# Distance products of a graph layer on two groups of 32 partitions, issued in pairs

## The chip, the cores and the metric

One Trainium2 chip, one of its cores. The metric is the device time of the whole program in microseconds (us), the median of several runs.

## The reference, cut to what matters

A graph layer and a gated feed-forward layer with a top-k choice of rows, over 8 batches of 1024 nodes with 128 features. The part that the change touches is the distance matrix of the graph layer:

```python
s = x @ w_se.T + b_se                     # 1024 x 3 per batch
sq = jnp.sum(s * s, axis=-1)
dist = sq[:, :, None] + sq[:, None, :] - 2.0 * jnp.einsum('bnd,bmd->bnm', s, s)
A = jnp.exp(-dist) * mask                 # mask is the adjacency input
msg = jax.nn.relu(x @ w_msg.T + b_msg)
x_nmp = jnp.einsum('bnm,bmd->bnd', A, msg)
# x_conv: two 1-D convolutions (1 and 17 taps) with batch norm; then a GRU cell
# over concat(x_conv, x_nmp), a residual, a layer norm, the top-k feed-forward
```

## The kernel before

Each engine has a program written out by hand, and semaphores order them; within an engine everything runs in program order. `over_batches` runs `step(b, q, first, last)` for the 8 batches, then `ffn_step` for the 8 feed-forward blocks. Features stand on the partitions (128) and the 1024 nodes of a batch in two halves of 512.

TensorE's step is: `conv1`, `embedding`, `messages`, `conv_common` (its end raises g1_ps), `conv_even` with `state_back` of the batch before inside it, `conv_odd`, `adjacency`, then the gates of the GRU. Nearly all of these are products of 128x128 weights with 512 columns; those of `three` (lines 1164 to 1166) split each operand into a high and a low part.

`adjacency` works through NU = 16 units u = (t, h): t is a tile of 128 rows of the 1024x1024 matrix, h a half of its columns. `front(b, u)` makes one distance product into bank D0 or D1 (line 1261) and transposes four 128x128 blocks of the adjacency into M0 or M1 (line 1265). ScalarE takes the exponential of the bank (`exps`, line 662), VectorE multiplies it by the transposed adjacency (`weigh`, line 955), and three units later TensorE multiplies the result into the messages (line 1285, two records each, called N here). The fronts of units 0, 1 and 2 run early, inside `conv_odd`, ahead of its taps 3, 5 and 7 (`EARLY`). Two banks and two buffers are in use for each step: the product of unit u waits for the exponential of u - 2, the transposes of u for the weighing of u - 2.

The distance product needs U and V, matrices of 128 partitions. Every three rows of s stand several times on the partitions: high and low parts of s at partitions 0 and 32 (with -2 in V), squares and ones at 64 and 96; all others are zero. The product runs over all 128 partitions. To build them, ScalarE's `embed` writes wk from the bank of `embedding`: `Identity` for partitions 0 to 63 (line 591), `Square` for 64 to 127 (line 593), and copies wk to sH, the high part (line 598). VectorE's `distance_lo` makes the low part sL (line 918). ScalarE's `common_part` waits for g1_ps and writes G1 (line 621); `distance_hi` writes U and V from sH with a mask as scale and another as bias (lines 606, 608); VectorE's `distance_operands` adds sL by masks (lines 925, 926). Masks come from `constants`, rows of weights and biases from `rows_of_embedding`.

VectorE runs `state_to_nodes` (line 933) and `moments2` (line 806) of the batch before between `distance_lo` and `distance_operands`. In b = 2 to 6 it carries three `rank` steps (lines 980 to 983) between weighings 1 and 6; in the last batch one rank stands ahead of `moments2` and two behind `distance_operands`. On POOL `residual` (line 530) waits for G1 and for sL, and `statistics2`, `row_numbers`, `products`, `base_rows` come after it. ScalarE runs `normalise2` (line 651) after the exponentials of units 1, 2, 3 and 5, and `conv_hi` after 4 and 6.

Of the kernel before, what the change touches and what calls it, by code (L numbers as in the profile page):

```python
# [39 lines left out]
S = 3  # L40
# [12 lines left out]


C_ID, C_TRI, C_MASK = 0, P, 2 * P
U_HI, U_LO, U_ONE, V_HI, V_LO, V_ONE = range(6)
N_CONST = 2 * P + 6


def constants():  # L60

    c = np.zeros((P, N_CONST), np.float32)
    c[:, C_ID:C_ID + P] = np.eye(P)
    c[:, C_TRI:C_TRI + P] = np.tril(np.ones((P, P)), -1)
    m = c[:, C_MASK:]
    for j in range(2):
        for i in range(S):
            r = S * j + i

            m[0 + r, U_HI] = 1  # L70
            m[32 + r, U_LO] = 1
            for q in (0, 32):
                m[q + r, V_HI if j == 0 else V_LO] = -2

            m[64 + r, U_HI if j == 0 else U_LO] = 1
            m[64 + r, V_ONE] = 1
            m[96 + r, U_ONE] = 1
            m[96 + r, V_HI if j == 0 else V_LO] = 1
    return c


# [3 lines left out]
V_WR = V_MSG + D  # L85
N_LOADED = V_WR + D

V_SC1, V_SC2, V_SH1, V_SH2, V_T1, V_T2, V_GB, V_NHB, V_EXP = (
    N_LOADED + k for k in (0, 1, 2, 3, 4, 5, 6, 8, 9))
N_VEC = V_EXP + T  # L90


# [6 lines left out]
def rows_of_embedding(a):  # L99

    r = np.zeros((P,) + a.shape[1:], a.dtype)
    for q in range(4):
        for j in range(2):
            r[32 * q + S * j:32 * q + S * (j + 1)] = a
    return r


# [20 lines left out]
def build(nc, x, adj, vectors, weights, conv2_w, const, out):  # L128
    ctx = ExitStack()
    with ctx:  # L130
        def sb(name, shape, dt=F32):
            return ctx.enter_context(nc.sbuf_tensor(name, shape, dt))
# [4 lines left out]
        def sem(name):  # L137
            return ctx.enter_context(nc.semaphore(name))
# [9 lines left out]
        def mask(k):  # L148
            return cst[:, C_MASK + k:C_MASK + k + 1]

        vec = sb("vec", [P, N_VEC])
        def col(k, n=1):
            return vec[:, k:k + n]
# [35 lines left out]
        xc = ef[:, :, PH:PH + HALF]  # L189
        nmH, nmL = sH, sL  # L190
        msgF = sb("msgF", [P, T, D])
        tr = sb("tr", [P, NH, HALF])
        tz = sb("tz", [P, NH, HALF])
        ga = sb("ga", [P, NH, HALF])
# [28 lines left out]
        ridx = sb("ridx", [P, 2, T], U32)  # L223
        sel = [nc.dram_tensor(f"sel{b}", (HALF, ROW), F32).ap() for b in range(B)]

        N_PARAM = 10
        T0_TAPS, T0_FREE = N_W // N, -(-(N_W + (K2 + KO) * D) // N)

        D0, D1 = bank("D0"), bank("D1")
# [19 lines left out]
        ef_ok, efH_ok, efL_ok = sem("ef_ok"), sem("efH_ok"), sem("efL_ok")  # L249
        g1_ps, g1_ok, pre_ok, y2_ok = sem("g1_ps"), sem("g1_ok"), sem("pre_ok"), sem("y2_ok")  # L250
        s_ps, s_ok, sH_ok, sL_ok = sem("s_ps"), sem("s_ok"), sem("sH_ok"), sem("sL_ok")
        UV0_ok, UV_ok = sem("UV0_ok"), sem("UV_ok")
        m_ps, mb_ok, msg_ok = sem("m_ps"), sem("mb_ok"), sem("msg_ok")

# [30 lines left out]
        def wait(eng, s, b, per, k):  # L285

            v = b * per + k
            if not isinstance(v, int) or v > 0:
                eng.wait_ge(s, v)
# [17 lines left out]
        def half(h):  # L307
            return slice(h * HALF, (h + 1) * HALF)
# [259 lines left out]
        def _(act):  # L568
# [16 lines left out]
            def embed(b):  # L585

                for h in range(NH):
                    wait(act, s_ps, b, NH, h + 1)
                    if h == 0:
                        wait(act, xcL_ok, b - 1, 2, 2)  # L590
                    nc.scalar.activation(wk[0:64, half(h)], Mb[h][0:64, :], ACT.Identity,
                                         bias=vec[0:64, V_BSE:V_BSE + 1]).then_inc(s_ok, 1)
                    nc.scalar.activation(wk[64:P, half(h)], Mb[h][64:P, :], ACT.Square,
                                         bias=vec[64:P, V_BSE:V_BSE + 1]).then_inc(s_ok, 1)

                for h in range(NH):
                    wait(act, s_ok, b, 2 * NH, 2 * h + 2)
                    nc.scalar.activation(sH[:, half(h)], wk[:, half(h)], ACT.Copy).then_inc(sH_ok, 1)

            def distance_hi(b):  # L600

                wait(act, d_ps, b - 1, NU, NU)
                for h in range(NH):
                    hs = half(h)
                    wait(act, sH_ok, b, NH, h + 1)
                    nc.scalar.activation(U[:, hs], f32(sH[:, hs]), ACT.Identity, bias=mask(U_ONE),
                                         scale=mask(U_HI)).then_inc(UV0_ok, 1)
                    nc.scalar.activation(V[:, hs], f32(sH[:, hs]), ACT.Identity, bias=mask(V_ONE),
                                         scale=mask(V_HI)).then_inc(UV0_ok, 1)
# [7 lines left out]
            def common_part(b):  # L617

                wait(act, g1_ps, b, 1, 1)
                wait(act, e_ok, b - 1, NH, 1)  # L620
                nc.scalar.activation(G1, C0[:, :], ACT.Identity, bias=col(V_SH2), scale=col(V_SC2)).then_inc(g1_ok, 1)
# [11 lines left out]
            def normalise(b):  # L633

                wait(act, rstd_ok, b, 1, 1)
                for t in range(T):
                    i = nc.scalar.activation(xn[:, t, :], xall[:, b % NX, t, :], ACT.Identity,
                                             bias=nmr[:, t:t + 1], scale=rstd[:, t:t + 1])
                    if t % TH == TH - 1:
                        i.then_inc(xn_ok, 1)  # L640
# [79 lines left out]
            def step(b, q, first, last):  # L720
                relu_conv1(b)
                if not first:
                    candidate(b - 1, 1)
                hi_of_differences(b)
                if first:
                    act.wait_ge(w2_in, 16)
                    hi_of_weights(3)
                embed(b)
                common_part(b)
                distance_hi(b)  # L730
                relu_msg(b)
                if not last:
                    normalise(b + 1)
                exps(b)
                if not last:
                    copy_xT(b + 1, 1 - q)
                hi_of_nmp(b)
                gates(b, 0)
                candidate(b, 0)
                gates(b, 1)  # L740
# [49 lines left out]
        def _(dve):  # L790
# [49 lines left out]
            def parameters():  # L840

                dve.wait_ge(vec_in, 16)
                dve.wait_ge(prep_pool, 5)
                small(TT(col(V_SC1), col(V_G1), col(V_T1), ALU.mult), False)
                small(TT(col(V_SC2), col(V_G2), col(V_T2), ALU.mult))

                small(TT(col(V_T1), col(V_M1), col(V_SC1), ALU.mult), False)
                small(TT(col(V_T2), col(V_M2), col(V_SC2), ALU.mult))
                small(TT(col(V_SH1), col(V_B1), col(V_T1), ALU.subtract), False)
                small(TT(col(V_SH2), col(V_B2), col(V_T2), ALU.subtract), False)  # L850

                small(TT(col(V_GB, 2), col(V_BIH, 2), col(V_BHH, 2), ALU.add))
                small(TS(col(V_GB, 2), col(V_GB, 2), 0.5, None, ALU.mult), False)
                small(TS(col(V_NHB), col(V_BHH + 2), 0.5, None, ALU.mult), False)
                assert n_dve == N_PARAM

            def lo_of_weights(n):
# [48 lines left out]
            def add_msg_bias(b):  # L906
                for h in range(NH):
                    wait(dve, m_ps, b, NH, h + 1)
                    if h == 0:
                        wait(dve, nm_ps, b - 1, NU, NU)  # L910
                    TT(msgF[:, h * TH:(h + 1) * TH, :], Db[h][:, :].rearrange("p (t d) -> p t d", t=TH),
                       bmsg.unsqueeze(1).broadcast_to([P, TH, D]), ALU.add).then_inc(mb_ok, 1)

            def distance_lo(b):
                for h in range(NH):
# [93 lines left out]
            def step(b, q, first, last):  # L1009
# [10 lines left out]
                else:  # L1020
                    blend(b - 1, 1)
                lo_of_differences(b)
                distance_lo(b)
                if not first:
                    state_to_nodes(b - 1, Nb)
# [133 lines left out]
        def _(pe):  # L1159
# [87 lines left out]
            def front(b, u):  # L1247


                t, h = divmod(u, NH)  # L1250
                if u == 0:
                    wait(pe, UV_ok, b, 2 * NH, 2 * NH)
                    if b == 0:
                        pe.wait_ge(adj0_in, 48)
                    else:
                        wait(pe, adj_in, b, 16, 0)
                    wait(pe, msg_ok, b, NH, NH)
                    wait(pe, s_ok, b, 2 * NH, 2 * NH)
                if u >= NH:
                    wait(pe, exp_ok, b, NU, u + 1 - NH)  # L1260
                MM(Db[h][:, :], U[:, t * P:(t + 1) * P], V[:, half(h)], start=True, stop=True).then_inc(d_ps, 1)  # L1261
                if u >= NH:
                    wait(pe, A_ok, b, NU, u + 1 - NH)
                for k in range(TH):
                    i = TR(Mb[h][:, k * P:(k + 1) * P], adjb[:, h * TH + k, t * P:(t + 1) * P], ident)  # L1265
                i.then_inc(k_ps, 1)
# [184 lines left out]
```

## Time and profile before

| what | value |
| --- | --- |
| median of 3 runs | 605.76 us (604.7 to 606.81) |
| profiled execution | 605.97 us, span 603.9 us |
| TensorE matmul busy | 567.5 us, 94% of the span, 2592 instructions |
| VectorE busy | 427.6 us, 71% |
| ScalarE busy | 340.1 us, 56% |
| POOL busy | 279.2 us, 46% |
| distance products | 128 instructions |

The time is that of the whole program; the span runs from the first to the last instruction. Busy time of TensorE is modelled: consecutive products overlap in the records, so what a product costs is read from the distance between starts, not from its record. Two timelines of different engines have one clock, so that a wait on one is found as an end on another.

### The profile page before, as it was taken

Reading aid. Unit: us, or ns where it says so; the run is one execution under the profiler, and the core shown is the slowest. Engines: PE = TensorE matmul, PEld = TensorE weight load, DVE = VectorE, ACT = ScalarE, POOL = GpSimd, SP = SyncE. Lnnn points to the kernel's source line nnn. Section 1 sums busy time; section 2 is a strip of 40 time slices with the busy share of each in tenths; the row PEclk is TensorE's granted clock in tenths of the full one; section 3 lists DMA queues with packets and bytes.
Section 4 is the critical chain, followed back from the end, with each engine's and each line's share of the span. In section 5 each row is a group of like instructions: output and inputs, shape, how many; then the busy total and the mean of one; then the engine's idle time right before and its main releaser. Section 6 shows DMA issues by size and latency. Waiting matters only on the chain.

```text
span 603.9 us, 8067 instructions
## 1 busy us (share of the span) xinstructions
PE 567.5 (94%) x2592; PEld 413.0 (68%) x2592; DVE 427.6 (71%) x1009; ACT 340.1 (56%) x590; POOL 279.2 (46%) x326
## 2 busy tenths in 40 slices
PE   3999999999999999999999999999999999799970
PEld 2776787678866886688667876787678866566530
DVE  5855366678696869588869877887777868688420
ACT  3864477546754676458645864477546563365530
POOL 2700065305653483429260928074613562267773
PEclk9999999999999999999999999999999999899995
DMA  8530700270017100730055002700170017013120
GB/s 291 219 92 2 278 1 0 71 278 2 1 51 270 63 2 4 233 148 2 1 150 235 0 1 66 283 2 0 57 293 1 1 49 231 2 40 110 57 84 26
DMA packets 34393, 55.78 MB, mean 92 GB/s; under 512 B 2338, under 2 KB 23861, under 8 KB 34224
## 3 DMA queue, kind: packets, MB, share of 16 engines
q1 hardware_dynamic: 30256, 48.95, 23.2%
q0 software_dynamic: 4096, 6.33, 3.1%
q8 instruction: 20, 0.33, 0.2%
q14 instruction: 21, 0.17, 0.1%
HBM read 44.74 MB, written 14.75 MB: 99 GB/s over the span
## 4 chain that ended last, share of the span: by engine, by line
PE 87%; DVE 6%; issue 2%; POOL 1%; ACT 1%; DMA 1%; POOLq 0%; DVEq 0%
PE N L1285 17%; PE C L1164 11%; PE C L1165 10%; PE C L1166 10%; PE M L1265 9%; PE D L1261 5%; PE N L1378 3%; PE M L1165 2%; PE M L1166 2%; PE M L1164 2%; PE D L1197 2%; PE D L1164 2%; PE D L1165 2%; PE D L1166 2%; PE D L1173 1%
## 5 line engine op out<-in xcount | busy, mean ns | idle before, releaser
L662 ACT ACTIVATE tr<-D 128x512 f32<-128x512 f32 x128 | 76.4, 597 | 104.5 <-PE D L1261 96.8
L1265 PEld LDWEIGHTS M<-cst,adjb 128*128 128x128 f32 x512 | 62.9, 140 | 40.6 <-issue 20.3
L1261 PE MATMUL D<-V,U 128*128 128x512 f32 x128 | 88.8, 694 | 0.0
L452 POOL TENSOR_TENSOR ga<-xT,gn 128x512 f32<-128x512 f32 x16 | 20.7, 1292 | 143.3 <-ACT gn L704 143.3
L955 DVE TENSOR_TENSOR tz<-tr,M 128x512 f32<-128x512 f32 x64 | 43.6, 684 | 52.0 <-ACT tr L662 51.3
L1265 PE MATMUL M<-cst,adjb 128*128 128x128 f32 x512 | 77.2, 273 | 1.9 <-DVE ga L955 1.9
L499 POOL DMA_INDIRECT sel<-R,ridx x64 | 64.1, 1001 | 20.2 <-issue 16.7
L1285 PE MATMUL N<-tz,msgF 128*128 128x512 f32 x128 | 64.2, 593 | 0.0
L1285 PE MATMUL N<-ga,msgF 128*128 128x512 f32 x128 | 64.2, 593 | 0.0
L955 DVE TENSOR_TENSOR ga<-tr,M 128x512 f32<-128x512 f32 x64 | 43.7, 682 | 21.6 <-ACT tr L662 21.5
L1164 PE MATMUL C<-ef,wc 128*128 128x512 f32 x136 | 56.1, 412 | 0.0
L1165 PE MATMUL C<-ef,wc 128*128 128x512 f32 x136 | 53.7, 394 | 0.0
L1166 PE MATMUL C<-ef,wc 128*128 128x512 f32 x136 | 53.6, 394 | 0.0
L982 DVE TENSOR_SCALAR_CACHE_REDUCE junk<-W,R 128x1024 bf16<-128x1024 f32 (+3 forms) x64 | 51.6, 807 | 1.4 <-ACT W L631 1.4
L460 POOL TENSOR_TENSOR W<-R,vec 128x512 f32<-128x512 f32 x14 | 16.3, 1185 | 71.2 <-DVE junk L983 54.1
L980 DVE TENSOR_SCALAR_CACHE_REDUCE junk<-W,R 128x128 bf16<-128x128 f32 (+6 forms) x56 | 41.4, 738 | 0.0
L1261 PEld LDWEIGHTS D<-V,U 128*128 128x128 f32 x128 | 24.3, 190 | 24.4 <-ACT tr L662 21.3
L510 POOL DMA_INDIRECT out<-xn,adjb x32 | 32.0, 1001 | 11.3 <-issue 8.8
L520 POOL TENSOR_TENSOR junk<-hab 128x512 f32<-128x512 f32 x8 | 10.6, 1320 | 48.2 <-ACT hab L573 48.2
L1164 PE MATMUL C<-bH,wc 128*128 128x512 f32 x72 | 29.3, 407 | 0.8 <-DVE bL L881 0.7
L1166 PEld LDWEIGHTS C<-ef,wc 128*128 128x128 f32 x136 | 25.6, 188 | 5.9
L1165 PEld LDWEIGHTS C<-ef,wc 128*128 128x128 f32 x136 | 25.7, 189 | 4.7
(223 smaller groups left out, 1401.6 us busy)
## 6 DMA issues: line engine op xcount, KB each, us to landing
adjb<-in_adj SPq DMA_DIRECT2D x7, 4096.0 KB, 13.3
adjb<-sel SPq DMA_DIRECT2D x8, 516.0 KB, 5.3
out<-R SPq DMA_DIRECT2D x8, 512.0 KB, 3.5
xall<-in_x SPq DMA_DIRECT2D x7, 512.0 KB, 5.6
adjb<-in_adj SPq DMA_DIRECT2D x2, 1024.0 KB, 8.0
adjb<-in_adj SPq DMA_DIRECT2D x1, 2048.0 KB, 7.8
adjb<-in_conv_w SPq DMA_DIRECT2D x1, 1088.0 KB, 7.5
sel<-R,ridx POOLq DMA_INDIRECT x64
```

Of the source, the lines that this page charges most:

```text
L499: nc.gpsimd.indirect_dma_start(sel[b], bass.IndirectOffsetOnAxis(ap=ridx[:, q, t:t + 1], axis=0), R[:, q, t, :], None, bounds_check=KEEP - ...
L510: nc.gpsimd.indirect_dma_start(out_rows, bass.IndirectOffsetOnAxis(ap=at, axis=0), O[:, p, c, :], None, bounds_check=B * N - 1, oob_is_err ...
L662: nc.scalar.activation(E[:, u % NE, :], Db[u % NH][:, :], ACT.Exp, scale=-1.0).then_inc(exp_ok, 1)
L955: TT(A[u % NA], E[:, u % NE, :], Mb[u % NH][:, :], ALU.mult).then_inc(A_ok, 1)
L980: TS(junk[:, k, 0:t * P], W[:, 0:t * P], w, None, ALU.is_ge, ALU.add, accum_out=acc[:, 0, t:t + 1])
L982: TS(junk[:, k, t * P:N], W[:, t * P:], w, None, ALU.is_gt, ALU.add, accum_out=acc[:, 1, t:t + 1])
L1164: MM(out_, wgt(0), hi, start=start, stop=False)
L1165: MM(out_, wgt(0), lo, start=False, stop=False)
L1166: return MM(out_, wgt(1), hi, start=False, stop=stop)
L1261: MM(Db[h][:, :], U[:, t * P:(t + 1) * P], V[:, half(h)], start=True, stop=True).then_inc(d_ps, 1)
L1265: i = TR(Mb[h][:, k * P:(k + 1) * P], adjb[:, h * TH + k, t * P:(t + 1) * P], ident)
L1285: MM(Nb[h][:, :], msgF[:, t, :], A[v % NA], start=t == 0, stop=t == T - 1).then_inc(nm_ps, 1)
```

## The change

`constants` and `rows_of_embedding` lay out the 24 rows of U and V (high, low, squares, ones, for both parts j) within one group of 32 partitions, and repeat this group at partitions 0, 32, 64 and 96. `embed` writes wk over all 128 partitions with `Identity`, and a second activation writes sqf (the buffer of xn, free at that time): on the rows of squares a copy of the same value, on all others one. VectorE's new `squares` multiplies wk by sqf. The copies to sH are a function of their own, `embed_hi`, behind `common_part`. `normalise` waits for `squares` of the batch before. In `front`, the even unit issues both products of its row tile, the first on partitions 0 to 31 into D0, the second on partitions 32 to 63 into D1; it waits for the exponential of u - 1. The odd unit only transposes.

```diff
+QR = 32
+GR = 2 * S
@@ constants: the masks
-            m[0 + r, U_HI] = 1
-            m[32 + r, U_LO] = 1
...
+    for z in range(0, P, QR):
+        m[z + 2 * GR:z + 4 * GR, SQ_ON], m[z + 2 * GR:z + 4 * GR, SQ_OFF] = 1, 0
+        for j in range(2):
+            r = slice(z + S * j, z + S * (j + 1))
...
+            m[rows(0), U_HI] = 1
+            m[rows(1), U_LO] = 1
...
@@ build
+        sqf = xn[:, :, :].rearrange("p t d -> p (t d)")
@@ embed
-                    nc.scalar.activation(wk[0:64, half(h)], Mb[h][0:64, :], ACT.Identity,
-                                         bias=vec[0:64, V_BSE:V_BSE + 1]).then_inc(s_ok, 1)
-                    nc.scalar.activation(wk[64:P, half(h)], Mb[h][64:P, :], ACT.Square,
-                                         bias=vec[64:P, V_BSE:V_BSE + 1]).then_inc(s_ok, 1)
-
-                for h in range(NH):
-                    wait(act, s_ok, b, 2 * NH, 2 * h + 2)
+                    nc.scalar.activation(wk[:, half(h)], Mb[h][:, :], ACT.Identity,
+                                         bias=col(V_BSE)).then_inc(s_ok, 1)
+                    nc.scalar.activation(sqf[:, half(h)], Mb[h][:, :], ACT.Identity, bias=col(V_SQB),
+                                         scale=mask(SQ_ON)).then_inc(s_ok, 1)
+
+            def embed_hi(b):
+
+                for h in range(NH):
+                    wait(act, sq_ok, b, NH, h + 1)
                     nc.scalar.activation(sH[:, half(h)], wk[:, half(h)], ACT.Copy).then_inc(sH_ok, 1)
@@ normalise
                 wait(act, rstd_ok, b, 1, 1)
+                wait(act, sq_ok, b - 1, NH, NH)
@@ ScalarE, step
                 embed(b)
                 common_part(b)
+                embed_hi(b)
                 distance_hi(b)
@@ parameters
+                dve.wait_ge(cst_in, 16)
+                small(STT(col(V_SQB), col(V_BSE), mask(SQ_ON), mask(SQ_OFF), ALU.mult, ALU.add), False)
@@ VectorE
+            def squares(b):
+
+                for h in range(NH):
+                    wait(dve, s_ok, b, 2 * NH, 2 * h + 2)
+                    TT(wk[:, half(h)], wk[:, half(h)], sqf[:, half(h)], ALU.mult).then_inc(sq_ok, 1)
@@ VectorE, step
                 lo_of_differences(b)
+                squares(b)
                 distance_lo(b)
@@ front
-                if u >= NH:
-                    wait(pe, exp_ok, b, NU, u + 1 - NH)
-                MM(Db[h][:, :], U[:, t * P:(t + 1) * P], V[:, half(h)], start=True, stop=True).then_inc(d_ps, 1)
+                if h == 0:
+                    wait(pe, exp_ok, b, NU, u)
+                    for z in range(NH):
+                        rows = slice(QR * z, QR * (z + 1))
+                        MM(Db[z][:, :], U[rows, t * P:(t + 1) * P], V[rows, half(z)], start=True,
+                           stop=True).then_inc(d_ps, 1)
```

## Rows read from the trace of the kernel before

**Rows 1.** Page, the chain that ended last, by engine

```profile
PE 87%; DVE 6%; issue 2%; POOL 1%; ACT 1%; DMA 1%; POOLq 0%; DVEq 0%
```

**Rows 2.** Timeline, TensorE: start us, us, engine line op out<-in xcount [idle before <-releaser]

```profile
167.29 0.60 PE L1265 MATMUL M<-cst,adjb 128*128 128x128 f32 x4
167.72 1.02 PE L1285 MATMUL N<-tz,msgF 128*128 128x512 f32 x2
168.19 0.79 PE L1261 MATMUL D<-V,U 128*128 128x512 f32 x1
168.82 0.60 PE L1265 MATMUL M<-cst,adjb 128*128 128x128 f32 x4
```

**Rows 3.** Timeline, TensorE, the first distance product of b = 2 among the taps

```profile
160.06 0.40 PE L1261 MATMUL D<-V,U 128*128 128x512 f32 x1
160.29 0.60 PE L1265 MATMUL M<-cst,adjb 128*128 128x128 f32 x4
```

**Rows 4.** Timeline, TensorE's weight loads (PEld), same stretch as rows 2

```profile
168.16 0.19 PEld L1261 LDWEIGHTS D<-V,U 128*128 128x128 f32 x1 [0.24 <-ACT tr L662]
168.59 0.48 PEld L1265 LDWEIGHTS M<-cst,adjb 128*128 128x128 f32 x3 [0.24 <-issue]
```

**Rows 5.** Timeline, TensorE, units 8 and 9 of b = 2

```profile
173.94 0.66 PE L1265 MATMUL M<-cst,adjb 128*128 128x128 f32 x4 [0.38 <-DVE ga L955]
174.43 1.02 PE L1285 MATMUL N<-tz,msgF 128*128 128x512 f32 x2
...
175.61 0.66 PE L1265 MATMUL M<-cst,adjb 128*128 128x128 f32 x4
```

**Rows 6.** Timeline, VectorE, weighings 1, 6 and 7 of b = 2

```profile
163.17 0.69 DVE L955 TENSOR_TENSOR tz<-tr,M 128x512 f32<-128x512 f32 x1 [1.36 <-ACT tr L662]
...
173.21 0.67 DVE L955 TENSOR_TENSOR ga<-tr,M 128x512 f32<-128x512 f32 x1
...
174.88 0.67 DVE L955 TENSOR_TENSOR ga<-tr,M 128x512 f32<-128x512 f32 x1
```

**Rows 7.** Timeline, ScalarE, from the last embedding activation of b = 2

```profile
148.16 0.69 ACT L593 ACTIVATE wk<-M,vec 64x512 f32<-64x512 f32 x1
148.87 1.15 ACT L598 ACTIVATE sH<-wk 128x512 fp32r<-128x512 f32 x2
150.99 0.78 ACT L621 ACTIVATE tz<-C,vec 128x512 f32<-128x512 f32 x1 [0.97 <-PE C L1166]
151.67 0.80 ACT L606 ACTIVATE U<-sH,cst 128x512 fp32r<-128x512 f32 x1
...
160.49 0.60 ACT L662 ACTIVATE tr<-D 128x512 f32<-128x512 f32 x1 [1.77 <-PE D L1261]
...
163.03 0.87 ACT L651 ACTIVATE R<-xall,nmr,rstd 128x128 f32<-128x128 f32 x2
```

**Rows 8.** Timeline, VectorE, low part to last update of V, b = 2

```profile
149.54 1.30 DVE L918 TENSOR_TENSOR sL<-wk,sH 128x512 fp32r<-128x512 f32 x2
152.12 1.28 DVE L933 TENSOR_TENSOR xall<-xall,N 128x512 f32<-128x512 f32 x2 [1.28 <-PE N L1236]
...
157.27 0.74 DVE L926 SCALAR_TENSOR_TENSOR V<-sL,cst,V 128x512 fp32r<-128x512 f32 x1
```

**Rows 9.** Timelines, ScalarE, VectorE and TensorE, last batch

```profile
468.03 0.78 ACT L621 ACTIVATE tz<-C,vec 128x512 f32<-128x512 f32 x1 [0.96 <-PE C L1166]
...
469.17 1.28 DVE L933 TENSOR_TENSOR xall<-xall,N 128x512 f32<-128x512 f32 x2 [1.29 <-PE N L1236]
...
475.51 0.74 DVE L926 SCALAR_TENSOR_TENSOR V<-sL,cst,V 128x512 fp32r<-128x512 f32 x1
...
480.70 1.27 DVE L955 TENSOR_TENSOR tz<-tr,M 128x512 f32<-128x512 f32 x2
...
477.09 0.40 PE L1261 MATMUL D<-V,U 128*128 128x512 f32 x1
...
481.43 0.66 PE L1265 MATMUL M<-cst,adjb 128*128 128x128 f32 x4
```

More of the change, by code:

```diff
@@ L55 @@
 C_ID, C_TRI, C_MASK = 0, P, 2 * P
-U_HI, U_LO, U_ONE, V_HI, V_LO, V_ONE = range(6)
-N_CONST = 2 * P + 6
+U_HI, U_LO, U_ONE, V_HI, V_LO, V_ONE, SQ_ON, SQ_OFF = range(8)
+N_CONST = 2 * P + 8
+QR = 32
+GR = 2 * S
 def constants():
@@ L65, in constants, with rows @@
     m = c[:, C_MASK:]
-    for j in range(2):
-        for i in range(S):
-            r = S * j + i
-            m[0 + r, U_HI] = 1
-            m[32 + r, U_LO] = 1
[L72 to L78, printed above, removed]
+    m[:, SQ_OFF] = 1
+    for z in range(0, P, QR):
+        m[z + 2 * GR:z + 4 * GR, SQ_ON], m[z + 2 * GR:z + 4 * GR, SQ_OFF] = 1, 0
+        for j in range(2):
+            r = slice(z + S * j, z + S * (j + 1))
+            def rows(k):
+                return slice(r.start + GR * k, r.stop + GR * k)
+            m[rows(0), U_HI] = 1
+            m[rows(1), U_LO] = 1
+            for k in (0, 1):
+                m[rows(k), V_HI if j == 0 else V_LO] = -2
+            m[rows(2), U_HI if j == 0 else U_LO] = 1
+            m[rows(2), V_ONE] = 1
+            m[rows(3), U_ONE] = 1
+            m[rows(3), V_HI if j == 0 else V_LO] = 1
     return c
@@ L86 @@
 N_LOADED = V_WR + D
-V_SC1, V_SC2, V_SH1, V_SH2, V_T1, V_T2, V_GB, V_NHB, V_EXP = (
-    N_LOADED + k for k in (0, 1, 2, 3, 4, 5, 6, 8, 9))
+V_SC1, V_SC2, V_SH1, V_SH2, V_T1, V_T2, V_GB, V_NHB, V_SQB, V_EXP = (
+    N_LOADED + k for k in (0, 1, 2, 3, 4, 5, 6, 8, 9, 10))
 N_VEC = V_EXP + T
@@ L101, in rows_of_embedding @@
     r = np.zeros((P,) + a.shape[1:], a.dtype)
-    for q in range(4):
-        for j in range(2):
-            r[32 * q + S * j:32 * q + S * (j + 1)] = a
+    for z in range(0, P, QR):
+        for j in range(2 * 4):
+            r[z + S * j:z + S * (j + 1)] = a
     return r
@@ L224, in build @@
         sel = [nc.dram_tensor(f"sel{b}", (HALF, ROW), F32).ap() for b in range(B)]
-        N_PARAM = 10
+        N_PARAM = 11
         T0_TAPS, T0_FREE = N_W // N, -(-(N_W + (K2 + KO) * D) // N)
@@ L251, in build @@
         s_ps, s_ok, sH_ok, sL_ok = sem("s_ps"), sem("s_ok"), sem("sH_ok"), sem("sL_ok")
+        sq_ok = sem("sq_ok")
         UV0_ok, UV_ok = sem("UV0_ok"), sem("UV_ok")
```

## The prediction

> **What bounds the kernel now.** I read four views, in this order. The chain of waits of the page puts 87% of the chain that ended last on TensorE [rows 1], so time is won or lost where TensorE's own stream gets shorter or longer. The timeline of TensorE in the adjacency loop shows how tightly that stream is packed. From one group of four transposes to the next (167.29 to 168.82) pass 1.53 us [rows 2]: 0.43 for the transposes, then 1.10 for the message product N and one distance product D together. D's record is 0.79 long and begins while N still streams, so its own share must come from elsewhere: among convolution taps, where nothing blurs it, D starts at 160.06 and the next work at 160.29, which is 0.23 [rows 3]. That leaves 0.87 for N, and 0.43 + 0.87 + 0.23 is the whole 1.53: no idle time, and D is paid in full, 16 times a batch. The timeline of the weight loads shows one load running ahead: D's at 168.16 while N streams, the transposes' at 168.59 when D has its turn [rows 4].
>
> The loop isn't packed everywhere. In the batches that carry three ranks inside the loop (b = 2 to 6), transposes 8 start only at 173.94, on "DVE ga", and transposes 9 at 175.61 [rows 5], each just after a weighing on VectorE ends (173.21 + 0.67 = 173.88; 174.88 + 0.67 = 175.55), and between 163.17 and there VectorE's listing has no gap [rows 6]. So in five of eight batches VectorE sets the pace up to row tile 4, TensorE behind it.
>
> **The pair.** Now a row tile pays 2 x 0.23 = 0.46 for its two products. Afterwards they stand back to back on two groups of 32 partitions. No row shows two products in the array at once, so the price has two ends. Below: both stream together and the pair costs one, 0.23. Above: they don't overlap, 0.46, and both changes from a full-height product to one of 32 rows and back empty the pipeline. The nearest rows for that are D's record of 0.40 against its share of 0.23 [rows 3], a tail of 0.17, and the transposes after a stop, 0.49 to the next product instead of 0.43 [rows 2, 5], 0.06; so 0.46 + 2 x 0.23 = 0.92. My value: the second product's weights are loaded when the first one streams, as the one load ahead suggests [rows 4], and a load takes at most what one transpose takes with its load, 0.43 / 4 = 0.11 [rows 2]; then 0.11 + 0.23 = 0.34. Changing between transposes and products costs nothing visible in the 1.53, and I take the new change to be of that kind. So a pair saves g = 0.46 - 0.34 = 0.12 us (from +0.23 down to -0.46).
> By the Trainium skill (TensorE: Matmul & The Clock Gate, The mechanism) products on different row groups start about 4 ns apart; no run here shows it yet. By that the pair would cost about 0.24 and the sum below would give 598.1.
>
> **Embedding chain, ScalarE.** Four activations of 64 partitions at 0.69 each become four of 128 partitions: the exponential of 128x512 from the same kind of bank takes 0.60 [rows 7], so no change. The two copies to sH now wait for the square (squares on VectorE, two products of 128x512) and stand behind common_part. The squares fit where sL stood, 149.54 for 1.30 us [rows 8], and are done at 150.84, before G1 even starts at 150.99 [rows 7]: hidden. The copies, 1.15 us, now follow G1 and push the U and V activations, relu and normalise by as much; the first exponential waited 1.77 for its product at 160.49 [rows 7], which covers it.
>
> **Embedding chain, VectorE.** sL waits for the first copy: 150.99 + 0.68 + 0.60 = 152.27, then two of 0.65 until 153.57. Behind it queue state_to_nodes (now at 152.12), moments2 and the four U and V updates, the last of which ends at 157.27 + 0.74 = 158.01 [rows 8]. All move by 153.57 - 152.12 = 1.45, to 159.46. The weights of D 0 are loaded 0.19 [rows 4] before 160.06 [rows 3], at 159.87, so 0.4 us are left: cost nothing in b = 1 to 6, covered by the taps between. If that cover went, each 0.1 us would cost 0.6 in six batches. Batch 0 has neither state_to_nodes nor moments2 and is further off. On POOL, residual waits for sL, and statistics2, row_numbers, products and base_rows queue behind it: 1.4 later. normalise2, which needs statistics2, starts at 163.03 now [rows 7]; it keeps about that place, since the exponential ahead of it comes earlier.
>
> **Last batch.** There a rank stands between state_to_nodes and moments2, and two more ranks stand between the last V update and the first weighing. G1 at 468.03 gives sL's end at 468.03 + 0.68 + 0.60 + 1.30 = 470.61 instead of state_to_nodes at 469.17: 1.44 later. V is ready at 475.51 + 0.74 + 1.44 = 477.69 where D 0 stood at 477.09, and the first weighing moves from 480.70 to 482.14. Transposes 2 already waited for that weighing (481.43 after 480.70 + 0.64), so they move by 1.44 whatever the first two pairs save [rows 9]. Cost 1.4 us, and six pairs left to save.
>
> **The wait of a pair.** A pair waits for the exponential just before it, not for the one before that; behind this wait on TensorE queue the transposes, N, and so VectorE. Tightest is pair (4,5): after the start of pair (2,3) ScalarE needs 0.43 to begin [rows 3, 7], an exponential of 0.60, a normalise2 of 0.87 and a second exponential of 0.60 [rows 7], together 2.50. TensorE gets there after 0.34 + 0.43 + 3 x 0.23 + 0.43 + 0.87 = 2.76. Hidden by 0.26.
>
> **Sum.** In b = 0 and 1, with no ranks in the loop, all eight pairs count: 16 g. In b = 2 to 6 VectorE gates transposes 8 and 9; its run begins with weighing 1 at 163.17, which now waits for transposes 1 instead of exponential 1 and can start 0 to 0.35 earlier; I take 0.2, since exponential 3, two steps on, gains less. Then the three pairs (10,11), (12,13), (14,15) count in full: 5 x (0.2 + 3 g). Last batch: 6 g - 1.4. Together 37 g + 1.0 - 1.4 = 37 g - 0.4 us; with g = 0.12 that is 4.0. The profiled execution took 605.97 us, of which 603.9 is the span; 605.97 - 4.0 = 602.0, and since the median of the runs is 0.2 lower, **601.8 us**.
>
> **Rivals.**
> Full overlap: the pair costs 0.23 to 0.28. g = 0.22 gives 37 x 0.22 - 0.4 = 7.7, 598.1 us. For it: two groups share no rows and write two banks. Against: only one weight load runs ahead in [rows 4].
> No overlap: the two are issued together but stream one after the other, g about 0, and the change doesn't do what it says; the early start of VectorE and the last batch cancel: 606 us. For it: no row shows overlap.
> Emptying the pipeline, the case on the other side: before each pair and after it TensorE lets everything in flight finish. With overlap the pair costs 0.23 + 2 x 0.17 = 0.57 without the reload and 0.23 + 2 x 0.23 = 0.69 with it, so g = -0.11 to -0.23. In b = 2 to 6 the present stall (0.38 before transposes 8, and 0.08 at transposes 9, which stand 1.18 after N instead of 1.10 [rows 2, 5]) absorbs part of the first five pairs. At -0.11: 16 x 0.11 = 1.8; 6 x 0.11 + 1.4 = 2.1; 5 x (5 x 0.11 - 0.46 + 3 x 0.11) = 2.1; in all 6.0, 611.8 us. At -0.23: 3.7 + 2.8 + 5 x (1.15 - 0.46 + 0.69) = 6.9, in all 13.4, 619 us. It decides as soon as a pair costs over 0.45. For it: every pair stands between full-height work on both sides. Against: the free change between transposes and products.
> The Trainium skill (TensorEngine Tiling (Array Packing), Key Properties) says that changing the tiling mode, not just the tile, drains TensorE. No row of this kernel shows such a change; by that rule the time would lie between 612 and 619.
> Operands late: the chain of 1.45 us on VectorE comes out over 0.4 longer, each 0.1 beyond that costing 0.6; 0.6 us longer, say, takes back 1.2.
>
> **How the numbers follow.** Forecast (pair 0.29 to 0.41): 0.30. Full overlap: 0.20. No overlap or a drain that eats just what the overlap wins: 0.17. Emptying the pipeline: 0.31. Operands late by enough to lose: 0.02. About 0.3%, 1.8 us, is what a measurement of this kernel can tell from no change; so faster 0.50, same 0.17, slower 0.33. The range, 598 to 614, reaches from full overlap into the drain and leaves out its dearer half; the forecast's own is 600 to 604.
>
> **What would show it.** The distance between the two D of a pair in the timeline (0.11 in my value, near 0 for full overlap, 0.23 for none); from N to the transposes over a pair 0.87 + 0.34, against 0.87 + 0.6 and more for a drain, with idle time or late weight loads on both sides; from one pair to the next 2.94 against 3.06 now. In b = 2 to 6 transposes 8 and 9 still follow VectorE, with a longer stall. In the last batch D 0 follows "DVE V". I'd be wrong if D 0 waits for V in b = 1 to 6, or if a pair waits for the exponential.

## The result, and the profile after

The changed kernel took 614.06 us (612.73 to 614.84, 6 runs) against 605.76 before: slower, ratio 1.0132, interval 1.0115 to 1.0148. The profiled execution took 612.82 us with a span of 610.7; before it was 605.97 and 603.9.

The page, head and part 1:

```profile
span 610.7 us, 8091 instructions
PE 574.7 (94%) x2592; PEld 396.1 (65%) x2592; DVE 435.4 (71%) x1026; ACT 333.0 (55%) x590; POOL 281.2 (46%) x326
```

TensorE is busy 7 us longer, as many as the span grew, with the same 2592 products. The loop shows where. This is TensorE's timeline over one pair of b = 2, to be laid beside [rows 2]:

```profile
171.03 0.60 PE L1290 MATMUL M<-cst,adjb 128*128 128x128 f32 x4
171.47 1.02 PE L1310 MATMUL N<-ga,msgF 128*128 128x512 f32 x2
172.42 0.50 PE L1285 MATMUL D<-V,U 32*128 32x512 f32 x2
172.85 0.65 PE L1290 MATMUL M<-cst,adjb 128*128 128x128 f32 x4
173.34 1.02 PE L1310 MATMUL N<-ga,msgF 128*128 128x512 f32 x2
174.20 0.60 PE L1290 MATMUL M<-cst,adjb 128*128 128x128 f32 x4
```

and its weight loads, to be laid beside [rows 4]:

```profile
171.36 0.30 PEld L1310 LDWEIGHTS N<-ga,msgF 128*128 128x128 f32 x2
...
172.42 0.18 PEld L1285 LDWEIGHTS D<-V,U 32*128 32x128 f32 x2 [0.76 <-issue]
172.84 0.42 PEld L1290 LDWEIGHTS M<-cst,adjb 128*128 128x128 f32 x4 [0.24 <-issue]
```

Both products of the pair stand in one row, x2, 0.50 long, as long as the record of one alone (the run with one product a stay, below): they stream together. But no load runs ahead across the change of division any more. Before, D's weights were loaded while N streamed; now the load starts at 172.42, 0.95 after N, whose share is 0.86 (173.34 to 174.20). That is 0.09 of waiting ahead of the pair. The transposes' load starts 0.43 after the pair, where one product streams for 0.23. The 0.20 between is the pair's own load, 0.11, which nothing hides now (it is "bare"), and 0.09 of waiting behind the pair; the run with the operands alone, below, tells the two apart. And from these transposes to the next N pass 0.49 instead of 0.44: 0.05, their first load being bare too. I call the time from the wait ahead to the bare load behind a stay in the narrow division. It costs 0.09 + 0.43 + 0.05 = 0.57 us, where the two products cost 0.46 before. "issue" in the brackets says that the engine waited for nothing that the profile shows, so for no semaphore.

The first pair among the taps, beside [rows 3], and units 8 and 9, beside [rows 5], on TensorE's timeline:

```profile
161.66 0.40 PE L1188 MATMUL C<-ef,wc 128*128 128x512 f32 x1
161.99 0.50 PE L1285 MATMUL D<-V,U 32*128 32x512 f32 x2
162.42 0.66 PE L1290 MATMUL M<-cst,adjb 128*128 128x128 f32 x4
...
176.02 0.65 PE L1290 MATMUL M<-cst,adjb 128*128 128x128 f32 x4
...
177.71 0.66 PE L1290 MATMUL M<-cst,adjb 128*128 128x128 f32 x4 [0.17 <-DVE ga L976]
```

From the last tap to the pair pass 0.33 where taps follow each other at 0.23: 0.10 again. Transposes 8 no longer wait for VectorE at all, as TensorE now comes late by itself; only transposes 9 still do.

ScalarE's timeline of the embedding chain, b = 2, beside [rows 7]:

```profile
152.84 0.78 ACT L632 ACTIVATE tz<-C,vec 128x512 f32<-128x512 f32 x1 [2.35 <-PE C L1188]
153.51 1.14 ACT L609 ACTIVATE sH<-wk 128x512 fp32r<-128x512 f32 x2
...
162.51 1.09 ACT L674 ACTIVATE tr<-D 128x512 f32<-128x512 f32 x2 [0.90 <-PE D L1285]
164.15 0.88 ACT L663 ACTIVATE R<-xall,nmr,rstd 128x128 f32<-128x128 f32 x2 [0.55 <-POOL nmr L450]
```

VectorE's of the same chain, beside [rows 8]:

```profile
151.37 1.29 DVE L933 TENSOR_TENSOR wk<-wk,xn 128x512 f32<-128x512 f32 x2
154.17 1.30 DVE L939 TENSOR_TENSOR sL<-wk,sH 128x512 fp32r<-128x512 f32 x2 [1.51 <-ACT sH L609]
155.39 1.27 DVE L954 TENSOR_TENSOR xall<-xall,N 128x512 f32<-128x512 f32 x2
...
160.24 0.74 DVE L947 SCALAR_TENSOR_TENSOR V<-sL,cst,V 128x512 fp32r<-128x512 f32 x1
```

V is ready at 160.98, 1.0 ahead of the pair at 161.99, and the first exponential still idles 0.90 for its product. The last batch, beside [rows 9], on VectorE's timeline:

```profile
481.86 0.74 DVE L947 SCALAR_TENSOR_TENSOR V<-sL,cst,V 128x512 fp32r<-128x512 f32 x1
...
486.79 1.27 DVE L976 TENSOR_TENSOR tz<-tr,M 128x512 f32<-128x512 f32 x2
```

and on TensorE's:

```profile
482.65 0.50 PE L1285 MATMUL D<-V,U 32*128 32x512 f32 x2 [0.56 <-DVE V L947]
...
487.52 0.66 PE L1290 MATMUL M<-cst,adjb 128*128 128x128 f32 x4
```

There the pair does wait for V, and transposes 2 for weighing 0.

Read from the starts on TensorE's timelines, the whole comes apart like this (us; the last six columns are experiments, told below; 2 to 6 are one figure because they agree within 0.03):

| stretch | before | after | full-height pair | operands alone | pair alone | four a stay | four, ranks later |
| --- | --- | --- | --- | --- | --- | --- | --- |
| first D to last N, b = 0 | 28.35 | 29.22 | 28.37 | 28.37 | 28.39 | 27.72 | 27.72 |
| b = 1 | 29.22 | 30.10 | 29.23 | 29.22 | 29.23 | 28.56 | 28.58 |
| b = 2 to 6, each | 29.97 | 30.48 | 29.86 | 29.98 | 29.87 | 29.52 | 29.52 |
| b = 7 | 28.41 | 29.42 | 28.70 | 28.93 | 28.35 | 28.37 | 28.02 |
| last N to next first D, b = 1 to 6 | 33.44 | 33.53 | 33.41 | 33.44 | 33.41 | 33.42 | 33.42 |
| the same, b = 7 | 33.43 | 34.16 | 34.12 | 34.15 | 33.42 | 34.11 | 33.42 |
| last N of b = 7 to the end | 98.39 | 98.63 | 98.43 | 99.90 | 98.40 | 98.62 | 99.69 |

After less before: 0.87 + 0.88 + 5 x 0.51 + 1.01 in the loops, 6 x 0.09 + 0.73 ahead of them, 0.24 behind: 6.8 us, which is the difference of the spans.

### The profile page after: what moved, and what is told of

Read it like the earlier page. It is cut to its first block and busy times, and to the rows that moved or that the text cites. A ratio compares the mean times of both kernels' runs of the same rounds, so it can differ in the third digit from the quotient of the medians.

```text
span 610.7 us, 8091 instructions
## 1 busy us (share of the span) xinstructions
PE 574.7 (94%) x2592; PEld 396.1 (65%) x2592; DVE 435.4 (71%) x1026; ACT 333.0 (55%) x590; POOL 281.2 (46%) x326
## 5 line engine op out<-in xcount | busy, mean ns | idle before, releaser
L674 ACT ACTIVATE tr<-D 128x512 f32<-128x512 f32 x128 | 73.6, 594 | 94.0 <-PE D L1285 87.8
L1290 PEld LDWEIGHTS M<-cst,adjb 128*128 128x128 f32 x512 | 58.4, 141 | 45.6 <-issue 33.2
L1290 PE MATMUL M<-cst,adjb 128*128 128x128 f32 x512 | 80.6, 280 | 1.0 <-DVE ga L976 0.8
L1285 PEld LDWEIGHTS D<-V,U 32*128 32x128 f32 x128 | 11.8, 181 | 42.9 <-issue 32.8
L1285 PE MATMUL D<-V,U 32*128 32x512 f32 x128 | 31.9, 494 | 0.6 <-DVE V L947 0.6
```

The source lines that it names most:

```text
L674: nc.scalar.activation(E[:, u % NE, :], Db[u % NH][:, :], ACT.Exp, scale=-1.0).then_inc(exp_ok, 1)
L1285: MM(Db[z][:, :], U[rows, t * P:(t + 1) * P], V[rows, half(z)], start=True, stop=True).then_inc(d_ps, 1)
```

## The experiments

The first four ask what a pair pays for: theory 1 is the emptying of the pipeline around 32-row work, theory 2 the pair's wait and the later operands, and a third is that the two products don't overlap.

**Pairs at full height.** The changed kernel with the masks in the first group alone and

```diff
-                        rows = slice(QR * z, QR * (z + 1))
-                        MM(Db[z][:, :], U[rows, t * P:(t + 1) * P], V[rows, half(z)], start=True,
+                        MM(Db[z][:, :], U[:, t * P:(t + 1) * P], V[:, half(z)], start=True,
```

> Pairs as in the changed kernel, with its waits and its operand chain, but each product over all 128 partitions (the masks are zero outside the first group, so the product is the same). Theory 1, emptying the pipeline around 32-row work costs 0.35 us a pair: gone here, a pair costs 2 x 0.23 = 0.46, and from the first product of a batch to the last message product b = 0 takes 28.4 us as before (29.2 in the changed kernel); the time comes back to 605 to 607 us. Theory 2, the pair's wait for the exponential and the later operands cost the time: they are all still here, so 612 to 614 us.

Measured 606.69 us, ratio to before 1.0016 (1.0003 to 1.0029). TensorE's timeline over a pair:

```profile
169.45 1.02 PE L1309 MATMUL N<-ga,msgF 128*128 128x512 f32 x2
169.91 1.03 PE L1284 MATMUL D<-V,U 128*128 128x512 f32 x2
170.77 0.60 PE L1289 MATMUL M<-cst,adjb 128*128 128x128 f32 x4
```

From N to the transposes pass 1.32, which is 0.86 for N and 0.46 for the pair: the sum without any waiting. All waits and the operand chain are still there, so the 7.4 us between this median and the changed kernel's (6.2 between the spans, 604.5 and 610.7) belong to the division into 32 rows alone. Theory 2 keeps the rest, under 1 us: the span is 0.6 above that of the kernel before.

**Groups of 64 partitions.** As after, but

```diff
-                        rows = slice(QR * z, QR * (z + 1))
+                        rows = slice(2 * QR * z, 2 * QR * (z + 1))
```

with the masks in groups 0 and 2 alone.

> As the changed kernel, but the two groups are of 64 partitions (0 to 63 and 64 to 127). Theory 1: the pipeline is emptied for this division as for the other, and both products overlap: a pair costs 0.58 us, 613 to 614.5 us. Rival: what costs is the small height of 32; then a pair costs 0.46 or less and the time falls under 609 us.

Measured 613.42 us, ratio 1.0129 (1.0109 to 1.0150). TensorE's timeline:

```profile
171.67 1.02 PE L1310 MATMUL N<-ga,msgF 128*128 128x512 f32 x2
172.62 0.50 PE L1285 MATMUL D<-V,U 64*128 64x512 f32 x2
173.05 0.66 PE L1290 MATMUL M<-cst,adjb 128*128 128x128 f32 x4
```

0.95 and 0.43 as with 32 rows. Both divisions cost the same, so the small height of 32 isn't the cause.

**Both on one group.** As after, with `rows = slice(0, QR)` for both products.

> As the changed kernel, but both products of a pair stand on the first group of 32 partitions, so that they can't overlap. Theory 1 (they overlap now, and the 0.43 us from the pair to the transposes are one product and the emptying): the distance grows to 0.65 and 64 pairs cost 64 x 0.22 = 14 us more, 627 to 629 us. Rival (they stream in turn now, and 0.43 is just two products): nothing changes, 613 to 615 us.

Measured 625.65 us, ratio 1.0331 (1.0299 to 1.0364). TensorE's timeline:

```profile
174.08 0.73 PE L1285 MATMUL D<-V,U 32*128 32x512 f32 x2
174.74 0.66 PE L1290 MATMUL M<-cst,adjb 128*128 128x128 f32 x4
```

From the pair to the transposes 0.66 instead of 0.43: one product more. So they do overlap on two groups, and the 0.43 holds one product and 0.20 besides. The total fell 1.4 short of the low end: in b = 2 to 6 the loop grew by 31.94 - 30.48 = 1.46 instead of 8 x 0.23 = 1.84. In the changed kernel VectorE still held these loops up by 0.38 (30.48 against 30.10 in b = 1), and the longer stays swallow that.

**One product a stay.** Operands as after, the order and waits of before, each product on its group; against `front` of the kernel before:

```diff
+                rows = slice(QR * h, QR * (h + 1))
-                MM(Db[h][:, :], U[:, t * P:(t + 1) * P], V[:, half(h)], start=True, stop=True).then_inc(d_ps, 1)
+                MM(Db[h][:, :], U[rows, t * P:(t + 1) * P], V[rows, half(h)], start=True, stop=True).then_inc(d_ps, 1)
```

> Operands as in the changed kernel, but each unit issues its one product on its group of 32, with the wait of the kernel before: 128 stays of one product instead of 64 of two. Theory 1: each stay costs 0.09 + 0.43 + 0.06 = 0.58 us whatever is in it, so each product costs 0.35 more than before: 128 x 0.35 = 45 us, less some 2 that stalls absorb, 646 to 651 us. Rival (the products stream in turn and 0.43 is two of them): a stay of one costs 0.09 + 0.22 + 0.06 = 0.37, 0.14 more than before, 621 to 625 us.

Measured 648.71 us, ratio 1.0712 (1.0683 to 1.0741). TensorE's timeline:

```profile
177.76 0.50 PE L1284 MATMUL D<-V,U 32*128 32x512 f32 x1
178.19 0.66 PE L1288 MATMUL M<-cst,adjb 128*128 128x128 f32 x4
178.68 1.02 PE L1308 MATMUL N<-tz,msgF 128*128 128x512 f32 x2
179.63 0.50 PE L1284 MATMUL D<-V,U 32*128 32x512 f32 x1
```

0.95, 0.43, 0.49: one product in a stay costs what two on different groups do. The price belongs to the stay.

**Operands alone, and the pair alone.** The first has the changed kernel's operands with one full-height product a unit in the old order; the second is the kernel before with

```diff
-                if u >= NH:
-                    wait(pe, exp_ok, b, NU, u + 1 - NH)
-                MM(Db[h][:, :], U[:, t * P:(t + 1) * P], V[:, half(h)], start=True, stop=True).then_inc(d_ps, 1)
+                if h == 0:
+                    wait(pe, exp_ok, b, NU, u)
+                    for z in range(NH):
+                        MM(Db[z][:, :], U[:, t * P:(t + 1) * P], V[:, half(z)], start=True,
+                           stop=True).then_inc(d_ps, 1)
```

> Only the operand part of the change: layout, squares as a product, copies behind common_part; one full-height product a unit in the old order, with the old waits. Theory 1: hidden in b = 0 to 6, costs 1.0 to 1.4 us in the last batch, where the first product waits for V: ratio 1.001 to 1.0025. Theory 2 (the operands cost the time of the change): 609 us or more.

> The kernel before with its own operands, but both full-height products of a row tile issued together, with the pair's wait for the exponential. Theory 1: the wait is hidden; weighing 1 comes earlier and b = 2 to 6 gain about 0.1 us each: 605 to 606 us. Theory 2 (the wait costs): 608 us or more.

Operands alone: 608.63 us, ratio 1.0032 (1.0013 to 1.0051). TensorE's timeline in the last batch:

```profile
477.88 0.50 PE L1283 MATMUL D<-V,U 128*128 128x512 f32 x1 [0.55 <-DVE V L947]
478.22 0.60 PE L1287 MATMUL M<-cst,adjb 128*128 128x128 f32 x4
...
482.75 0.66 PE L1287 MATMUL M<-cst,adjb 128*128 128x128 f32 x4 [0.22 <-DVE tz L976]
```

By the table b = 0 to 6 are as before, and the last batch costs 0.72 + 0.52 = 1.24. The profiled span is longer by more, 2.8, because of 1.5 behind the last N, where TensorE's granted clock stayed low for longer than before (last section). The time alone doesn't decide: 608.63 lies above the end of theory 1's range (607.6) and below the 609 of theory 2. The loops and the stretches between them do, for theory 1.

The first row above also tells the parts of a stay apart. It is a full-height product that VectorE kept waiting, and its load starts only with it, at 477.88, so it is bare too: the record is 0.50 as in a stay, against 0.40 in [rows 3], and the transposes follow after 0.34, which is 0.11 for the load and 0.23 of streaming. There the division doesn't change. The 0.43 of a stay is 0.09 more, and that is the wait behind it.

Pair alone: 605.21 us, ratio 0.9994 (0.9982 to 1.0006): no cost of the wait, and 0.10 gained in each of b = 2 to 6.

**Four products a stay.** If the price belongs to the stay, it pays with four. As after, but units 4 to 7 and 8 to 11 (in the last batch 4 to 7) issue four products at once, on all four groups, into D0, D1, C0 and C1, which are free by then; the other units are full-height pairs. The part with the four products:

```diff
...
+                if quad(b, u):
+                    if u % 4 == 0:
+                        wait(pe, exp_ok, b, NU, u)
+                        wait(pe, y2_ok, b, 2, 2)
+                        for z in range(4):
+                            rows = slice(QR * z, QR * (z + 1))
+                            ts = slice((t + z // 2) * P, (t + z // 2 + 1) * P)
+                            MM(bank_of(b, u + z)[:, :], U[rows, ts], V[rows, half(z % 2)], start=True,
+                               stop=True).then_inc(d_ps, 1)
...
```

> As the changed kernel, but units 4 to 7 and 8 to 11 have their four products in one stay, on four groups of 32 into banks D0, D1, C0, C1 (in the last batch units 4 to 7 alone); all others are full-height pairs (over four copies, so their exponential has the scale -0.25). Theory 1: a stay costs 0.58 us whatever is in it, so four products cost 0.58 instead of 4 x 0.23 = 0.93. b = 0 and 1 gain 0.7 each; in b = 2 to 6, where VectorE gates units 8 and 9, only the two products that leave units 10 and 11 count, 0.46 each, and 0.1 for the earlier weighing; the last batch gains 0.35 and loses the 1.0 of its late operands. In all 1.4 + 2.8 - 0.65 = 3.5 us less than before, 602.5. Rival (no more than two products overlap): a stay of four costs 0.81, the gain falls to 0.24 + 1.6 + 0.5 - 0.9, about 1.5: 604.5 us or more.

Measured 603.63 us, ratio 0.9966 (0.9950 to 0.9981), faster than both kernels. TensorE's timeline, b = 1:

```profile
108.89 1.02 PE L1326 MATMUL N<-tz,msgF 128*128 128x512 f32 x2
109.84 0.50 PE L1295 MATMUL D<-V,U 32*128 32x512 f32 x2
109.85 0.50 PE L1295 MATMUL C<-V,U 32*128 32x512 f32 x2
110.28 0.66 PE L1305 MATMUL M<-cst,adjb 128*128 128x128 f32 x4
110.77 1.02 PE L1326 MATMUL N<-tz,msgF 128*128 128x512 f32 x2
```

0.95, 0.44, 0.49 with four. The time lies between theory 1's 602.5 and the rival's 604.5; the 0.44 from the four products to the next load, as with a single one, decides against the rival. The gains by the table are 0.63 and 0.66 in b = 0 and 1, near the 0.7 expected, and 0.45 in each of b = 2 to 6 instead of 0.56. The last batch came out as expected: 0.04 gained in the loop and 0.68 lost ahead of it, 0.64 lost against 0.65. The shortfall (span 2.6 less, expected 3.5) is mainly in b = 2 to 6, 0.55, behind the last N, 0.23, and ahead of the first D, where 0.22 more passed than before.

**The last batch's ranks later.** The same with ranks 5 and 6 behind distance_operands and rank 7 with its indices behind weighing 3; against the run with four products a stay:

```diff
-                    if last:
-                        rank(b - 2, q, 5)
                     moments2(b - 1)
                 distance_operands(b)
                 if last:
+                    rank(b - 2, q, 5)
                     rank(b - 2, q, 6)
-                    rank(b - 2, q, 7)
-                    indices(b - 2, q, 1)
...
+                    if last and u == 3:
+                        rank(b - 2, q, 7)
+                        indices(b - 2, q, 1)
```

> As the run with four products a stay, and in the last batch the three ranks of VectorE that stood around the operands come later: two behind the last update of V, one behind weighing 3. Theory 1: the first product of the last batch no longer waits for V, transposes 2 not for weighing 0, 1.0 to 1.5 us less than without: 601 to 601.5. Rival (the last batch's delay is made up behind the loop, where VectorE sets the pace): no difference between the two.

Measured 603.49 us, ratio 0.9947 (0.9929 to 0.9965). The trace shows the 0.69 + 0.35 = 1.04 of the last batch gone (columns seven and eight of the table), as theory 1 said. The total missed the 601 to 601.5 and doesn't show the gain: the medians of the last two runs differ by 0.14, and the times scatter from 601.23 to 605.13. The spans do show it: their median is 600.3 over the seven executions of this run and 601.3 over the five of the run without, 1.0 less (the profiled one alone, 601.4, had 1.07 more behind the last N). What hides it in the times lies outside the spans: time less span was 3.3 to 3.7 in four of these seven executions and 2.1 to 2.5 in all others of the two runs. What takes that time, no run shows.

## Why the prediction was wrong

**The step that failed is the pair's price.** I took 0.34 us, on the reading that a change into and out of the narrow division is as free as that between transposes and products. It measured 0.57, so the term that I put at nothing, the two changes, is 0.23: 0.09 of waiting on either side and 0.05 for the bare load behind. In the sum it turned 37 g from +4 to -4. The mechanism is that of my own rival of an emptied pipeline, to which I gave 0.31. That its lower end was also 0.57 is luck: it had 0.17 of waiting on either side and no bare load. Its time at that price, 611.8, lies near the profiled execution's 612.8. That the range ended at 614.0, only 0.06 below the median, is luck too and says nothing for the step.
The Trainium skill (TensorEngine Tiling (Array Packing), Key Properties) says that changing the tiling mode drains TensorE; the trace agrees, with 0.09 us of waiting ahead of a stay and 0.09 behind it, 64 times.

**What in the trace could have spoken for it.** [rows 4] showed D's weights loaded while N streams, which saves their time; I used it only for the second product's weights and not to ask whether the first one's load may still run ahead when the division changes. The tail of 0.17 that I read off [rows 3] as a bound is twice the wait that was paid on either side, 0.09.

**The two products.** My 0.11 between them was wrong as well: they start together (x2 in one row, 0.50 long; with four within 0.01), so a pair streams in 0.23. By the Trainium skill (TensorE: Matmul & The Clock Gate, The mechanism) they start about 4 ns apart; the rows agree, with four starts at 109.84 and 109.85. A load of 0.11 is paid all the same, once, ahead of both and bare, so my 0.34 stands inside the 0.57 by luck. Overlap was the right rule for half of the price: overlap and emptying are both true, and only their sum counts.

**The rest of the sum held in the main.** Embedding chain: hidden in b = 0 to 6, as forecast; V had 1.0 left, more than the 0.4 I worked out, as the first update took 0.74 where it had taken 1.01, the pair's load no longer runs 0.19 ahead, and 0.10 of waiting ahead of the pair came on top. Squares: in the slot of sL's, 1.29. Last batch: 1.24 in the run with the operands alone against 1.4. The wait of a pair: hidden (pair alone, 605.21). The early start of VectorE: 0.10 a batch at full height against my 0.2. What VectorE's gate absorbs in b = 2 to 6: b = 0 and 1 lost 0.87 to 0.88 in the loop, b = 2 to 6 0.51, so 0.36, against 0.46. I had forecast that transposes 8 and 9 still follow VectorE; 8 no longer do. normalise2 did wait for POOL, 0.55 at 164.15, but stands nearer to its first product than before (2.16 after it against 2.97).

**What stays open.** The medians differ by 8.3, the profiled executions by 6.85. The spans show what the change itself takes: their median is 610.9 over the eight executions of the changed kernel and 604.0 over 33 of the kernel before that ran beside the experiments, 6.9 apart. Of the rest, part lies outside the span: time less span was 3.5 and 4.0 in two of those eight, 2.1 in the other six, and 1.8 to 2.2 in 31 of the 33. What takes that time, no run shows. The clock behind the loop, below, moves single executions by 1.1 to 1.5 within the span.

## What to carry to other kernels

A stay of TensorE in a row division (32 or 64 rows) among full-height work has a fixed price, here 0.34 us beyond one product of 512 columns, whether it holds one, two or four products, as long as they stand on different groups. Count products per stay, and not overlap alone: one costs 0.34 more than at full height, two 0.11 more, four 0.35 less. When a row of the trace shows a load running ahead, ask of each change whether it still may.

## What the runs showed that I had not expected

A stay of four products costs as much as one of one: 0.43 to 0.44 from the first start to the next load in both.

Behind the last batch TensorE's granted clock falls to the lower of its levels, and in some executions it stays there longer than in others. Stretches of 2 us of the kernel before (stretch, length, busy us and count of TensorE, weight loads, VectorE, ScalarE, POOL, then the granted clock, 1.00 for 2.4 GHz, and the DMA's share and GB/s):

```profile
518.00:520.00 2.00, 1.10 (x7) 0.69 (x5) 2.00 (x10) 1.53 (x3) 0.00 (x0) 1.00 0.00 0
520.00:522.00 2.00, 0.00 (x0) 0.00 (x0) 1.90 (x5) 1.03 (x1) 0.00 (x0) 1.00 0.00 0
522.00:524.00 2.00, 1.63 (x5) 1.30 (x6) 0.31 (x1) 0.21 (x1) 0.00 (x0) 0.67 0.00 0
524.00:526.00 2.00, 2.00 (x6) 1.61 (x5) 0.00 (x0) 1.09 (x2) 0.83 (x1) 0.50 0.00 0
526.00:528.00 2.00, 2.00 (x10) 1.24 (x9) 1.38 (x2) 0.00 (x0) 1.85 (x2) 0.97 0.03 8
```

and of the run with the operands alone:

```profile
522.00:524.00 2.00, 0.12 (x1) 0.12 (x1) 1.79 (x3) 0.33 (x1) 0.00 (x0) 0.82 0.01 4
524.00:526.00 2.00, 2.00 (x5) 1.61 (x6) 0.00 (x0) 0.43 (x1) 0.00 (x0) 0.50 0.00 0
526.00:528.00 2.00, 2.00 (x6) 1.52 (x6) 0.00 (x0) 0.86 (x2) 1.06 (x1) 0.50 0.04 8
528.00:530.00 2.00, 2.00 (x5) 1.21 (x4) 1.38 (x2) 0.00 (x0) 1.65 (x2) 0.50 0.00 0
530.00:532.00 2.00, 1.96 (x14) 1.42 (x12) 0.24 (x1) 0.88 (x2) 1.59 (x2) 0.98 0.20 70
```

In both TensorE first idles for VectorE's xTL, 3.27 us before and 3.48 in the other; then its clock is 0.50, 1.2 GHz, in one case until about 526 and in the other until about 530. The last row of the table goes with it: 98.39 us there, 99.90 here. It is about as large as the effects of the last batch that I wanted to measure, so for those the stretches of the trace decide and not the total.
